# Two layers on one core: 64 heads written out instead of looped, keys and coefficients read in place, routing products and gate shifts moved

### Which function is being tuned?

```python
# 8 heads, chunks of 64 tokens; a two-layer memory whose weights are updated by chunk gradients
grads    = grad(chunk_loss)(mem_ws, keys, lr, values)     # per batch, head, chunk
momentum = assoc_scan(mom_gate, -grads); updates = assoc_scan(1 - decay, momentum)
vals = silu(q @ (mem_w0 + updates[0])) @ (mem_w1 + updates[1])
vals = rmsnorm(vals) * (mh_gamma + 1) * sigmoid(sr @ w_gate)   # sr: tokens shifted by 63
s = shift_back(vals @ w_combine)
# mixture of 8 experts: one expert per token by the largest affinity
eid = argmax(x @ centroids.T); alpha = sigmoid(sum(x * centroids[eid]))
g = silu(x + alpha * (relu(xln @ w1[eid] + b1[eid]) @ w2[eid] + b2[eid]))
x = x + s * g
```

### What does the change do?

All 64 heads are written out in one Python loop, with constant addresses. The copies of keys (`yk`) and coefficients (`cf`) that were made at the first head of each batch go; their readers read `y_all` and `coef`, and the plain sum of the keys (`yb`) gets two buffers and is made a head earlier. The products that count and place tokens write unused columns of a score bank in place of the bank of `qa`, at another point of the step. The shift of the output gates moves to the end of the first layer. The row scaling moves from VectorE to ScalarE, and the coefficients and the scatter of rows come at other heads. In the final sum, the normalization of `fin_x` is folded into the bias and scale of the Silu, which becomes four instructions for each batch.

```diff
 def heads
-            for b in range(X_FIRST + 1):
-                for h in range(H):
-                    step((b, h + 1) if h + 1 < H else (b + 1, 0), (b, h), ...)
-            with eng.Fori(X_FIRST + 1, X_LAST + 1) as b:
-                for h in range(H):
-                    step((b, h + 1) if h + 1 < H else (b + 1, 0), (b, h), (b, h - 1) if h else (b - 1, H - 1))
...
+            at = lambda n: (n // H, n % H) if 0 <= n < B * H else None
+            for n in range(B * H + 1):
+                step(at(n + 1), at(n), at(n - 1))
 first layer, TensorE
+                def shifted_gates(first, last):
+                    rows = m.bank[2][:, E * first:E * last].rearrange("p (n e) -> p n e", e=E)
+                    pe.matmul(rows, m.ahead, m.gate_th[:, first:last, :], start=True, stop=False)
+                    pe.matmul(rows[:, 0:last - first - 1, :], m.behind, m.gate_th[:, first + 1:last, :], start=False, stop=True).then_inc(p_gate, 1)
...
                         chunk_sums(0, NT - T)
+                        pe.wait_ge(v_low, 2)
+                        shifted_gates(0, NT - T)
...
                         chunk_sums(NT - T, NT)
+                        pe.wait_ge(v_gate, 1)
+                        shifted_gates(NT - T, NT)
 second layer, TensorE
-                        scores(yk, qa_2, yb, qa, p_s0, SC_ORDER[:-1])
+                        yk, yw = [part[:, f[0], 0:2 * P] for part in m.y_all], yb[f[0] % 2]
...
+                        routing(s)
+                        scores(yk, qa_2, yw, qa, p_s0, SC_ORDER[:-1])
...
-                    if first_head(s) == 0:
-                        pe.wait_ge(a_qa, n + 1)
-                        pe.wait_ge(v_gate, 1)
-                        moved = QA[:, 0:NT * E].rearrange("p (n e) -> p n e", e=E)
...
-                        pe.wait_ge(v_moved, 1)
-                    if first_head(s) == 1:
...
-                        pe.matmul(QA[:, 0:NT * E], m.upper[:], flat, start=True, stop=True)
-                        pe.matmul(QA[:, NT * E:2 * NT * E], m.ones[:], flat, start=True, stop=True).then_inc(p_cnt, 1)
-                        pe.wait_ge(v_cnt, 1)
+                def routing(s):
+                    c = first_head(s)
+                    flat = oh.rearrange("p n e -> p (n e)")
+                    if c == 1:
+                        pe.wait_ge(v_oh, 1)
+                        pe.matmul(FREE, m.upper[:], flat, start=True, stop=True).then_inc(p_cnt, 1)
+                    if c == 2:
+                        pe.matmul(FREE, m.ones[:], flat, start=True, stop=True).then_inc(p_cnt, 1)
...
 second layer, ScalarE
-                    nc.scalar.activation(fin_f[c % 2], fin_f[c % 2], ACT.Silu).then_inc(a_g, 1)
+                    for t in range(T):
+                        n = c * T + t
+                        last = nc.scalar.activation(fin_f[c % 2][:, t, :], fin_f[c % 2][:, t, :], ACT.Silu, bias=token_q[:, 1, n:n + 1], scale=token_q[:, 2, n:n + 1])
+                    last.then_inc(a_g, 1)
+                def scale_rows(c):
+                    act.wait_ge(v_top, 1)
+                    for t in range(c * T, c * T + T):
+                        last = nc.scalar.mul(m.xl_all[:, t, 0:D], m.xl_all[:, t, 0:D], m.rr[:, 2, t:t + 1])
+                    last.then_inc(a_scaled, 1)
...
+                        if n == 0:
+                            act.wait_ge(v_lr, 1)
+                            spread(0)
...
+                    if s is not None and 1 <= k <= B:
+                        scale_rows(k - 1)
...
-                spread(0)
 second layer, VectorE
-                        w = cf[:, h, i * NC + 2 * i:i * NC + NC].unsqueeze(2).broadcast_to([P, ch, C])
+                        w = m.coef[:, at[0], at[1], i * NC + 2 * i:i * NC + NC].unsqueeze(2).broadcast_to([P, ch, C])
...
-                            nc.vector.tensor_copy(yk[0][:], high[:, 0:2 * P]).then_inc(v_y, 1)
-                            nc.vector.tensor_copy(yk[1][:], low[:, 0:2 * P]).then_inc(v_y, 1)
-                            nc.vector.tensor_tensor(yb[:], high[:, 2 * P:], low[:, 2 * P:], ALU.add).then_inc(v_y, 1)
...
-                            nc.vector.tensor_copy(cf[:], m.coef[:, bass.ts(f[0], 1), :, :].rearrange("p a h c -> p (a h) c")).then_inc(v_cf, 1)
...
+                        if n == 0:
+                            coefs(0)
...
-                    if s is not None and isinstance(s[0], int) and 3 <= k < 3 + B:
-                        scale_rows(k - 3)
...
+                    if f is not None and f[1] == H - 1 and f[0] + 1 < B:
+                        plain_keys(f[0] + 1)
+                        if k == 1:
+                            coefs(1)
...
+                        if 6 <= k < 4 + B:
+                            coefs(k - 4)
...
-                        last = nc.vector.tensor_scalar(fin_xn[q][:, t, :], fin_x[q][:, t, :], of(1, t), of(2, t), ALU.subtract, ALU.mult)
-                    link(last)
...
+                        last = nc.vector.scalar_tensor_tensor(fin_f[q][:, t, :], fin_f[q][:, t, :], token_q[:, 0, n:n + 1],
+                                                              fin_x[q][:, t, :], ALU.mult, ALU.add)
...
-                coefs(0)
-                heads(dve, step)
+                plain_keys(0)
...
+                heads(step)
 second layer, GpSimd
-                    t = T * (n_of(s) - 4) + part
+                    t = T * (n_of(s) - 6) + part
```

More of the change, by code:

```diff
@@ L119, in first_layer @@
             sem(n) for n in ("v_sc", "p_kq", "c_kq", "c_wv", "p_w", "c_high", "v_low", "p_md", "c_md"))
+        p_gate, v_gate = sem("p_gate0"), sem("v_gate0")
         d_c = sem("d_c0")
@@ L547, in scaled, with gates @@
                     nc.vector.tensor_scalar(m.wq, m.wq, m.cols[:, V_GR:V_GR + 1], None, ALU.mult).then_inc(v_sc, 1)
+                def gates(first, last, n):
+                    dve.wait_ge(p_gate, n + 1)
+                    nc.vector.tensor_scalar(m.gate_th[:, first:last, :], m.bank[2][:, E * first:E * last].rearrange("p (n e) -> p n e", e=E),
+                                            0.5, 0.5, ALU.mult, ALU.add).then_inc(v_gate, 1)
                 def low(g):
@@ L606, in step @@
                     if t == B + 2:
+                        gates(0, NT - T, 0)
                         low(5)
+                        gates(NT - T, NT, 1)
                 steps(step)
@@ L618, in attend @@
         w1 = pair("w1n", [P, D])
-        yb = sb("yb", [P, S - 2 * P])
-        yk = pair("yk", [P, 2 * P])
-        cf = sb("cf", [P, H, T * NC])
+        yb = [sb(f"yb{k}", [P, S - 2 * P]) for k in range(2)]
         s_sb = [sb(f"s_sb{k}", [P, S]) for k in range(2)]
@@ L643, in attend @@
         ids = [sb(f"ids{k}", [P, 1], I32) for k in range(RING)]
+        FREE = m.bank[6][:, 2 * P:]
         U, QA, EB, XB, VB = m.bank[0], m.bank[1], m.bank[2], m.bank[3], m.bank[7]
@@ L663, in attend @@
         late = carve(m.ew2[:].rearrange("p e k d -> p (e k d)"), [0])
-        fin_f, fin_xn, fin_x, fin_o = ([late(T, D) for k in range(2)] for _ in range(4))
+        fin_f, fin_x, fin_o = ([late(T, D) for k in range(2)] for _ in range(3))
         tiles = carve(m.xl_all[:].rearrange("p n r -> p (n r)"), [0])
@@ L682, in attend @@
         a_sh, a_qh, a_eh, a_xh, a_hi, a_mid = (sem(f"a_{k}") for k in ("sh", "qh", "eh", "xh", "hi", "mid"))
-        v_q, v_g, v_du, v_p0, v_p1, v_ms, v_acc, v_y, v_cf, v_xl, v_el = (
-            sem(f"v_{k}") for k in ("q", "g", "du", "p0", "p1", "ms", "acc", "yb", "cf", "xl", "el"))
+        v_q, v_g, v_du, v_p0, v_p1, v_ms, v_acc, v_y, v_xl, v_el = (
+            sem(f"v_{k}") for k in ("q", "g", "du", "p0", "p1", "ms", "acc", "yb", "xl", "el"))
         g_rs, g_rg, g_sl, g_ql, g_rest, g_lo = (sem(f"g_{k}") for k in ("rs", "rg", "sl", "ql", "rest", "lo"))
@@ L687, in attend @@
         a_made, v_made = sem("a_made"), sem("v_made")
-        d_c, v_lr, v_oh, v_top, v_cnt, v_placed, v_alpha, v_shifted, v_coef = (
-            sem(n) for n in ("d_c", "v_lr", "v_oh", "v_top", "v_cnt", "v_placed", "v_alpha", "v_shifted", "v_coef"))
-        p_gate, v_gate, v_moved, v_scaled = (sem(n) for n in ("p_gate", "v_gate", "v_moved", "v_scaled"))
+        d_c, v_lr, v_oh, v_top, v_placed, v_alpha, v_shifted, v_coef = (
+            sem(n) for n in ("d_c", "v_lr", "v_oh", "v_top", "v_placed", "v_alpha", "v_shifted", "v_coef"))
+        a_scaled = sem("a_scaled")
         p_cnt, p_shift, a_best, a_gates, g_start = (sem(n) for n in ("p_cnt", "p_shift", "a_best", "a_gates", "g_start"))
@@ L698, in attend, with heads @@
         s_fin, s_res = ([sem(f"{n}{k}") for k in range(2)] for n in ("s_fin", "s_res"))
-        g_held = sem("g_held")
         v_f, a_g, g_o, v_o = sem("v_f"), sem("a_g"), sem("g_o"), sem("v_o")
-        def heads(eng, step):
+        def heads(step):
             step((0, 0), None, None)
-            for b in range(X_FIRST + 1):
-                for h in range(H):
```

(174 more changed lines are left out.)

11 lines of the change are left out of this document (1 added, 10 removed).

### What did one profiled run look like?

One profiled execution on the slowest core, in us unless ns is written; L12 is line 12 of the kernel. 1 busy time (PEld: TensorE's weight loads), 2 busy tenths in 40 slices (PEclk: granted clock), 3 DMA queues, 4 the chain that ended last, 5 costly groups with the idle time before them and its releaser, 6 DMA issues. The chain is left out here.

```text
span 1157.7 us, 19878 instructions
## 1 busy us (share of the span) xinstructions
PE 1092.7 (94%) x6609; PEld 911.0 (79%) x6610; DVE 712.1 (62%) x1839; ACT 661.5 (57%) x1300; POOL 555.9 (48%) x574
## 2 busy tenths in 40 slices
PE   6998799999999999999998999989999899999994
PEld 4565677778888888888887888878888788888773
DVE  5886458787656565555555555555555455658885
ACT  6776356555565665555654555545555455656552
POOL 6885144677744444443443344434434433444443
PEclk9999699999999999999999999999999999999997
DMA  6310300003000000000000000000000000011221
GB/s 197 83 40 25 101 1 1 15 19 101 21 13 1 18 10 10 10 17 8 10 11 9 16 10 10 7 18 10 8 7 10 20 8 5 6 41 57 67 67 40
DMA packets 42125, 32.69 MB, mean 28 GB/s; under 512 B 4042, under 2 KB 36652, under 8 KB 41900
## 3 DMA queue, kind: packets, MB, share of 16 engines
q1 hardware_dynamic: 38484, 25.93, 7.7%
q0 software_dynamic: 2304, 4.74, 1.3%
q10 hardware_dynamic: 1248, 0.79, 0.2%
HBM read 18.30 MB, written 13.41 MB: 27 GB/s over the span
## 5 line engine op out<-in xcount | busy, mean ns | idle before, releaser
L1039 DVE TENSOR_TENSOR p_sb<-bank,cf 128x512 f32<-128x512 f32 (+3 forms) x512 | 218.8, 482 | 2.1 <-PE bank L739 1.5
L1232 POOL TENSOR_TENSOR sq_rest<-sq,sq_high 128x450 f32<-128x450 f32 x64 | 67.2, 1050 | 251.9 <-ACT sq_high L915 251.9
L762 PE MATMUL bank<-p_sb,du_t 128*128 128x450 f32 (+3 forms) x512 | 131.1, 399 | 0.0
L762 PE MATMUL bank<-p_sb,err_t 128*128 128x450 f32 (+3 forms) x512 | 131.0, 399 | 0.0
L762 PEld LDWEIGHTS bank<-p_sb,err_t 128*128 128x128 f32 x512 | 85.8, 191 | 40.3 <-DVE p_sb L1039 15.4
L762 PEld LDWEIGHTS bank<-p_sb,du_t 128*128 128x128 f32 x512 | 82.0, 190 | 43.8 <-issue 29.9
L1072 DVE SCALAR_TENSOR_TENSOR acc<-bank,rg,acc 128x128 f32<-128x128 f32 x224 | 62.8, 343 | 85.1 <-POOL rg L1220 85.1
L1236 POOL TENSOR_TENSOR sq_low<-sq_rest,sq_mid 128x450 bf16<-128x450 f32 x64 | 66.7, 1042 | 100.5 <-ACT sq_mid L932 100.3
L893 ACT ACTIVATE s_sb<-bank 128x512 f32<-128x512 f32 x64 | 38.3, 598 | 110.1 <-PE bank L739 110.1
L1108 DVE SCALAR_TENSOR_TENSOR du<-q_sb,bank 128x512 f32<-128x512 f32 x64 | 44.0, 688 | 88.9 <-PE bank L739 88.9
L887 ACT ACTIVATE xs<-bank 128x450 f32<-128x450 f32 x64 | 35.0, 547 | 109.7 <-PE bank L762 109.7
(11 more groups left out here) (302 smaller groups left out, 3133.4 us busy)
## 6 DMA issues: line engine op xcount, KB each, us to landing
sorted_rows<-coef SPq DMA_DIRECT2D x5, 516.0 KB, 5.0
rows<-sorted_rows SPq DMA_DIRECT2D x40, 64.5 KB, 1.8
x<-in_L_attn_inputs SPq DMA_DIRECT2D x8, 256.0 KB, 5.6
x_rows<-x SPq DMA_DIRECT2D x8, 256.0 KB, 2.3
ew<-in_L_ffn_w SPq DMA_DIRECT2D x8, 256.0 KB, 4.5
attn_out<-acc SPq DMA_DIRECT2D x7, 256.0 KB, 2.1
ew<-attn_out SPq DMA_DIRECT2D x7, 256.0 KB
ew<-ffn_rows SPq DMA_DIRECT2D x8, 192.0 KB
```

The costliest lines, as they stand in the source:

```text
L762: last = pe.matmul(out[:, P * i:QW], rows[:, i, :], p_sb[:, P_COL[i]:P_COL[i] + QW - P * i], start=False, stop=True, skip_group_check=True)
L1039: last = nc.vector.tensor_tensor(dst, src, w, ALU.mult)
L1232: nc.gpsimd.tensor_tensor(sq_rest[:], sq[:], sq_3[0][:], ALU.subtract).then_inc(g_rest, 1)
```

### How long did it take before?

| What | Before |
|---|---|
| median of 3 runs | 1158.44 us |
| time of the profiled execution | 1159.49 us |
| its span | 1157.7 us |
| TensorE busy (matmul) | 1092.7 us, 94% |
| VectorE busy | 712.1 us, 62% |
| ScalarE busy | 661.5 us, 57% |
| GpSimd busy | 555.9 us, 48% |
| mean granted TensorE clock | 0.977 |

### What did the forecast say?

TensorE was taken to bound the kernel where the change acts. Gains of 17.7 (jumps), 4 (batch 0), 2.5 (end) and 1 us (start), less 0.5 us, made about 25 us: 1134 us, between 1125 and 1143 us.

### Faster or slower?

The changed kernel takes 1116.89 us (median of 4 runs, 1116.49 to 1117.34) against 1158.47 us before (4 runs, 1157.41 to 1159.59).

The account below looks back on a forecast made before the run.

Parts of the forecast that it names:

- Jumps: Loop over batches 3 to 6: writing it out removes three stops of 3.9 us and about 6 us of clock, 17.7 us.
- No stops in straight code: Written-out heads: batches already straight show no "issue" stop, so none was expected in the longer straight code.
- the rival: Straight code stalls at each of 24 added heads, 3.9 us and as much clock; near 1290 us; chance of slower 0.04.
- that the loop costs only its jumps: Loop over batches 3 to 6: only its three backward jumps were priced, 17.7 us with the clock behind them.
- batch 0 at 4 us: Batch 0: less VectorE work and routing products outside the blocked bank give 4 us, from waits of 2.9, 1.0 and 0.5 us.
- The end: Final sums: four VectorE operations fewer per batch give 2.5 us of TensorE's waits for sq_low (2.9 us) and xs_low (2.0 us).
- The start: First head: later coefficients there give 1 us.
- the two costs set against the gain: About 0.5 us of gate shifting at the first layer's end, and some ScalarE delay from the moved row scaling, unsized.

### Why was the prediction wrong: three jumps priced well, most of the rest too low or left out?

**The main cause of the outcome is the loop.** With nothing but the loop over batches 3 to 6 written out, the kernel before took 1131.56 us, ratio 0.9768: 26.9 of the 41.6 us. Its trace is 27.2 us shorter: 18.0 us at the three jumps, 7.3 us in the other heads of the loop, 0.5 us at its entry and exit and 2.35 us in the last head of the kernel, less 1.0 us by which the first head of batch 0 ended later. The other 14.7 us come with the rest of the change; the copies at the first heads, the routing products and VectorE's order of work in batch 0 each cost time when they were put back alone.

*Jumps: 17.7 us forecast, right.* The forecast took three stops of 3.9 us (the trace has 3.91, 3.67 and 3.87 us), in which TensorE waits for nothing that the profile shows, and about 6 us of work at the lower clock behind them. With the loop alone written out, the three heads behind a jump got 18.0 us shorter. With two batches for each pass, and so one jump, the kernel took 1147.24 us, and the one stop, 3.65 us, was no longer for twice the code. The first heads of batches that lost their jump there, still in the loop, take 16.62 us; measured against them, the three jumps cost 17.3 us. In the first stop of the kernel before, the DMA view from 630 to 635 us lists two instruction packets:

```profile
q8 instruction: 2, 0.03, 2.7%
```

The Trainium skill, "Runtime: NRT & Kernel Launch", section "Instruction fetch mechanics", says that instructions are fetched ahead in sequence only, and that a taken branch to a page that is not held waits for a DMA of that page. By that rule, the trace agrees: 3.9 us of idle TensorE with two packets of code in it, one between 630.8 and 631.5 us, just behind the last product, and one between 634.0 and 634.7 us, where TensorE goes on at 634.66 us. The two later stops hold two packets each as well; 15 us of straight code in the changed kernel, from 606 us on, hold one and no stop. The granted clock fell to 0.50 (the 1.2 GHz level) after that idle time. The runs show the cost; that the fetch makes the stop, and for which engine, is not shown.

*No stops in straight code: right.* The changed kernel has no "issue" wait after 300 us, and the rival, that each of the 24 added heads stalls as at a jump, did not come. Its time was summed wrong: 24 times 3.9 us and as much for the clock are 187 us, which on top of 1134 us is about 1321 us, not 1290.

*The step that failed first: that the loop costs only its jumps.* The forecast had no term for the heads inside the loop. The other 28 heads there gained 7.3 us when it was written out, 0.26 us each, with 0.5 us more at the loop's entry and exit. The trace of before held this: a head of batch 2 took 15.70 us and one inside the loop 15.94 us, with the same work. It isn't a wait that the list names; most of it lies in three steps from one product to the next, of 0.07 to 0.11 us each (medians over 24 heads). The largest is the step from the transpose of the expert's rows to the next product, in the kernel before

```profile
537.72 0.27 PE L788 MATMUL bank<-ident,rows 128*128 128x128 f32 x1
537.92 0.50 PE L739 MATMUL bank<-s_high,w1n_high 128*128 128x512 f32 x1
```

and with the loop alone written out:

```profile
537.90 0.27 PE L785 MATMUL bank<-ident,rows 128*128 128x128 f32 x1
537.97 0.49 PE L736 MATMUL bank<-s_high,w1n_high 128*128 128x512 f32 x1
```

0.20 us from start to start became 0.07 us. Both are less than the 0.27 us on record for the transpose, so the gap counts as busy time, and the engine looked full.

*The second: batch 0 at 4 us.* From the end of its first head to the end of its last, the two traces differ by 7.9 us. The forecast went by named waits of 2.9, 1.0 and 0.5 us. With VectorE's side work stacked again in the changed kernel, the time rose by about 4.5 us to 1120.69 us, with 4.0 us of waits for the sums' scaling. With the routing products (which count and place the tokens) and the gate shift back in the bank of `qa`, it rose by about 7.6 us to 1123.3 us (4.7 us in the trace), where the waits named sum to 1.8 us: three heads got 4.8 us longer, and the products that stand there, and what the head loses behind them, are not in a list of waits. Between the same two heads the first run lost 5.5 us and the second 4.8 us, more together than the 7.9 us that separate the two kernels: the two overlap in part, or something else in the change costs time there. No run separates this.

*The third: the copies, not in the sum.* The forecast spoke of less VectorE work without a term for the copies of keys and coefficients at the first heads. With the copies put back alone, the kernel took 1124.78 us, about 7.8 us more, of which the trace shows 6.7 us: 5.2 us at the first heads of batches 1 to 7, 0.9 us at the start of batch 0 and 1.05 us ahead of any copy, less 0.4 us elsewhere. At those first heads TensorE waits for `err_low`, which VectorE makes behind the copies, 1.4 us and then six times 0.4 us. The kernel before had the same waits, from 150 to 300 us and from 300 us on (total us, times, longest us):

```profile
PE bank L739 <- DVE err_low L1105: 1.4, 1, 1.4
PE bank L739 <- DVE err_low L1105: 2.4, 6, 0.4
```

The forecast named neither.

*The end: 2.5 us forecast from fewer operations in the final sums; the right size by luck.* The forecast took it from the last two waits. In the changed kernel that for `xs_low` fell from 2.0 to 0.9 us, but that for `sq_low`, which GpSimd makes, rose from 2.9 to 3.2 us. The last head got 2.6 us shorter, but with the loop alone written out, and the final sums unchanged, it got 2.35 us shorter too (16.19 to 13.84 us). The stretches show it (length, busy us of TensorE, its weight loads, VectorE, ScalarE and GpSimd, then granted clock, DMA share, GB/s): before, TensorE's granted clock falls behind the wait for `xs_low`, which ends at 1136.12 us,

```profile
1130.00:1137.00 7.00, 4.97 (x36) 4.15 (x36) 6.03 (x15) 2.26 (x5) 3.80 (x4) 0.91 0.08 26
1137.00:1144.00 7.00, 6.48 (x20) 4.86 (x18) 4.97 (x16) 0.48 (x1) 0.21 (x1) 0.60 0.26 72
```

and with the loop alone written out it stays up behind a wait of the same 2.0 us, which ends at 1111.24 us:

```profile
1104.00:1111.00 7.00, 5.21 (x43) 4.44 (x41) 6.96 (x17) 3.40 (x7) 3.58 (x4) 1.00 0.00 1
1111.00:1118.00 7.00, 5.73 (x29) 4.23 (x29) 4.08 (x14) 1.63 (x4) 1.25 (x2) 1.00 0.34 99
```

So most of it is the clock, not the four operations fewer. Why the clock fell in one and not in the other stays open, and no run changed the final sums alone.

*The start, 1 us forecast, and the two costs set against the gain.* The first head ended 2.25 us earlier. The second layer's first product came 0.75 us later (125.06 against 124.31 us), and with the gate shift back in the second layer it came at 124.13 us, which fits the 0.5 us set against the gain for the shift; but the same code up to that product differed by 1.05 us between two other runs, so the size is not shown. From there to the first copy of `vals` the changed kernel is 3.0 us shorter: TensorE's wait for `s_low` fell from 3.3 to 0.4 us, and that for `err_low` rose from 0.3 to 1.1 us. No run changed the start alone, and with the loop alone written out, which leaves the start as it was, the first head ended 1.0 us later.

ScalarE's delay from the row scaling had no size in the forecast. The eight heads beside it, from the third of batch 0 to the second of batch 1, run at about 14.20 us (one at 14.72 us), where undisturbed ones take 13.73 us. With the row scaling back on VectorE, the two of batch 1 take 13.73 us. So about 0.5 us a head is shown for two heads; for all eight it is an estimate of 4 us, of which the waits for `du_t` name 0.9 us. The later waits for `du_t`, 3.5 us beside the heads of batch 7, have another cause, as they stayed when the row scaling was back on VectorE:

```profile
PE bank L772 <- ACT du_t L941: 3.5, 6, 0.6
```

They cost little: from the third to the seventh head of batch 7, a head takes 14.56 us, against 14.62 us before.

### What carries over to other kernels?

Price a loop by setting one of its passes beside the same work written out in the same trace, head by head, and not by its stops alone: here the jumps cost 18 us and the register-addressed heads another 7 us that no wait list names. A wait is only the visible part of a detour on a full engine: put the detour's own instructions, and the clock where it falls behind the wait, in the sum. A short copy at the start of every batch counts as often as there are batches.

### What did the runs show that was not expected?

A jump back cost the same over 16 heads (21.84 us for the head behind it, one jump) as two of the three over 8 heads (21.86 and 22.02 us; the first took 23.31 us). And a wait of 2.0 us at the end of the kernel was followed by a granted clock of 0.60 in one kernel and of 1.00 in another. Batch 0 shows the same: behind a wait of 2.05 us in the kernel before, the granted clock was 0.73 from 205 to 210 us, and behind one of 2.67 us, with VectorE's side work stacked again, it stayed at 1.00.
